# A conditioned mixture of experts on one core: three steps moved in the order of work (GpSimd's second low half, the fifth unit's low product, the turn of the gates)

## Chip, cores and metric

One NeuronCore of one Trainium2 chip. The metric is the device time of one execution in microseconds; the median of three runs is given.

## What is computed

Two sequences (B = 2) of T = 512 tokens with D = 128 features. Cut to what matters:

```python
h = layernorm(x) * ln_g + ln_b                       # over the 128 features
h_norm = (h - h.mean(1)) * rsqrt(h.var(1) + 1e-8)     # over the 512 tokens
gamma, beta = split(mlp(subj_emb[subject_ids]))       # softplus(gamma)
h = h_norm * gamma + beta
probs = softmax(h @ router_w)                         # 8 experts
gates, idx = top_k(probs, 2); gates /= gates.sum()
combine[n, e] = gate of expert e for token n, or 0
hid  = relu(h @ exp_w1[e] + exp_b1[e])                # 128 -> 512, every expert
eout = hid @ exp_w2[e] + exp_b2[e]                    # 512 -> 128
y = x + sum_e eout * combine
out = y with its features turned in pairs by theta and phi
```

## The kernel before

Features lie on the partitions and tokens on the free axis. A *group* is one expert with one sequence (16 groups), a *unit* is a group's quarter of the 512 hidden columns (64 units). The groups go: experts 0, 1, 2 of the first sequence, the same of the second, expert 3 with both, then experts 4 to 7 of the first and 4 to 7 of the second sequence.

Each float32 factor is split in a high part (rounded by a copy to the matmul's type) and a low part (the difference), and each product is three matmuls of 128x512: high by high, low by high, high by low. A unit is:
- TensorE, first product: `high_passes(u)` (w_hi and w_lo with h_hi) and `low_pass(u)` (w_hi with h_lo), into one of four z banks.
- ScalarE, `hidden(u)`: relu with bias into `hid_hi` (L626) and the same again in full into z (L628). In some units VectorE makes the high part by a cast (L882) instead.
- VectorE, `split_unit(u)`: `hid_lo` = z - hid_hi (L884).
- TensorE, `second_product(u)`: w_hi and w_lo with hid_hi, then, once hid_lo is there, w_hi with hid_lo, added up over the four units of a group in one of four o banks.
- VectorE, `weigh_group(g)`: (o + bias) * combine (L909), and GpSimd, `add_group(g)`, adds it to y_sum (L487).
The loop of TensorE at L1162 runs unit u's first product and then the second product of unit u - 3 (`LEAD`); before a first product it waits for `lo_ready` of unit u - 4. Every matmul is recorded at line 994 and every transpose at 997. All engines have their order written out by hand, and semaphores that count hold them together.

What the change touches:

GpSimd's list (L490 on) begins with the split of the weights: `copy_high(e, half)` (L387) rounds one half of an expert's weights, `split_low(e, half)` (L400) makes the low half. Half 0 is the first product's weights, half 1 the second's. It waits there for `xn_by_dve`, the count of normalised token tiles (four of each sequence; L715 on VectorE). Behind that stand the splits of experts 2 to 4, the additions of the groups, the splits of experts 5 to 7, `sine_arguments`, the rotation matrix and the turned weights of expert 7.

TensorE: `fifth_unit` runs unit 4 (expert 1) ahead of the loop, in an o bank, since four z banks hold units 0 to 3. Then the second sequence's tiles are transposed (`transpose_tokens(1, ...)`, each waiting for its tile), then `second_product(0)`.

The gates: VectorE's routing steps end in `combine` (L872). `combine_transpose` on TensorE waits for it, behind unit `COMBINE_T_AT`. ScalarE's `combine_columns` (L637) copies the result out of PSUM behind `hidden(COMBINE_T_AT)`. SyncE stores it to DRAM (L322), waits for the store, and issues eleven loads (L327) that spread each expert's row of gates over the 128 partitions. `weigh_first` (L896, in unit 19 of VectorE's list) is the first to use them, `weigh_group(1)` follows in unit 20. The second product of unit 20 reuses the bank of group 1 and waits for that.

ScalarE's `sines`, behind unit 28, wait for GpSimd's `sine_arguments` and stand in front of `hidden(29)`. VectorE's swap (L953, unit 52) waits until GpSimd has added the first sequence's last group (`y_added` at 12).

Of the kernel before, what the change touches and what calls it, by code (L numbers as in the profile page):

```python
# [14 lines left out]
P = 128  # L15
B = 2
T = 512
TT = T // P
E = 8
FF = 512  # L20
FC = FF // P
# [30 lines left out]
H_AT = 5  # L52
PREFILL = 4
EXP_AT = 12
COMBINE_T_AT = 16
MASKS_AT = 14
SINES_AT = 7 * FC
SWAP_AT = UNITS - 12
# [28 lines left out]
def group_parts(g):  # L87

    if g < GP:
        return g % FIRST, g // FIRST  # L90
    if g >= GL:
        return E - LAST + (g - GL) % LAST, (g - GL) // LAST
    return FIRST + (g - GP) // B, (g - GP) % B


def high_on_dve(u):
    return ROUTED <= u < SCALED - 2 * FC and u % FC == HIGH_BY_DVE


def highs_by_dve(u):  # L100

    return sum(high_on_dve(v) for v in range(u + 1))


def highs_by_act(u):
    return u + 1 - highs_by_dve(u)


def conditioned_experts_kernel(nc, x_tokens, x_features, subject_ids, theta, phi, params, exp_w, out):
# [3 lines left out]
    with ctx:  # L113
        def sb(name, shape, dtype=F32):
            return ctx.enter_context(nc.sbuf_tensor(name, shape, dtype))

        def sem(name):
            return ctx.enter_context(nc.semaphore(name))
# [6 lines left out]
        w_lo = [sb(f"w_lo{e}", [P, 2 * FF], F32R) for e in range(E)]  # L125
        h_all = sb("h_all", [P, B, 2, T // 2])
        h_hi = sb("h_hi", [P, B, 2, T // 2], F32R)
# [118 lines left out]
        xn_by_dve = sem("xn_by_dve")  # L246
# [27 lines left out]
        z_ready = sem("z_ready")  # L274
# [17 lines left out]
        def z_of(u):  # L292

            if u == PREFILL:
                return o_ps[1]
            return z_ps[u if u < PREFILL else (u - 1) % NZ][:, :]
# [49 lines left out]
        def _(pool):  # L346
# [38 lines left out]
            def copy_high(e, half):  # L385
                cols = slice(half * FF, (half + 1) * FF)
                nc.gpsimd.tensor_copy(w_hi[e][:, cols], w_raw[:, e, cols]).then_inc(w_hi_by_pool, 1)  # L387

            def split_low(e, half):

                cols = slice(half * FF, (half + 1) * FF)
                if (e, half) == (0, 1):
                    pool.wait_ge(w_hi_by_act, 1)
                elif (e, half) == (1, 0):
                    pool.wait_ge(w_hi_by_act, 2)
                elif e < 2:
                    pool.wait_ge(w_hi_by_pool, e + 1)
                else:
                    pool.wait_ge(w_hi_by_pool, 2 * e + half - 1)
                nc.gpsimd.tensor_tensor(w_lo[e][:, cols], w_raw[:, e, cols], w_hi[e][:, cols].bitcast(F32),  # L400
                                        ALU.subtract).then_inc(w_lo_ready, 1)
# [90 lines left out]
            copy_high(0, 0)  # L492
            split_low(0, 0)
            split_low(0, 1)
            split_low(1, 0)
            pool.wait_ge(xn_by_dve, B * TT)
            copy_high(1, 1)
            split_low(1, 1)
            split_expert(2)
# [47 lines left out]
        def _(act):  # L547
# [83 lines left out]
            def exponentials():  # L631
                act.wait_ge(shifted_ready, 1)
                nc.scalar.activation(e_prob[:, :, :], shifted[:, :, :], ACT.Exp).then_inc(e_prob_ready, 1)

            def combine_columns():
                act.wait_ge(combine_t_ps, 1)
                nc.scalar.copy(combine_t[:, :], combine_ps[0:E * B * TT, 0:P]).then_inc(combine_t_ready, 1)  # L637
# [7 lines left out]
            for u in range(SCALED):  # L645
# [4 lines left out]
                if u == EXP_AT:  # L650
                    exponentials()
                elif u == COMBINE_T_AT:
                    combine_columns()
# [338 lines left out]
        def _(pe):  # L992
            def mm(o, l, r, start=True, stop=True):
                return nc.tensor.matmul(o, l, r, start=start, stop=stop)  # L994
# [8 lines left out]
            def transpose_tokens(b, tiles):  # L1003
                for t in tiles:
                    pe.wait_ge(xn_by_dve, b * TT + t + 1)
                    m = transposed(xn_t[b][:, t // 2, t % 2 * P:(t % 2 + 1) * P], xn_tok[:, b * TT + t, :])
                    if t % 2 == 1:
                        m.then_inc(xn_t_ready, 1)
# [33 lines left out]
            def high_passes(u):  # L1042

                e, b = group_parts(u // FC)
                if u % FC == 0 and (u < UE or u >= UP and b == 0):
                    pe.wait_ge(w_lo_ready, 2 * e + 1)
                pe.wait_ge(lo_ready, u - NZ + 1 if u > AHEAD_TO else u - NZ)
                if u == UE:
                    pe.wait_ge(h_hi_ready, H_READY[b])
                z = z_of(u)  # L1050
                cols = slice(u % FC * P, (u % FC + 1) * P)
                mm(z, w_hi[e][:, cols], h_hi[:, b], True, False)
                mm(z, w_lo[e][:, cols], h_hi[:, b], False, False)
# [15 lines left out]
            def low_pass(u):  # L1069
                e, b = group_parts(u // FC)  # L1070
                if u in (0, UE):
                    pe.wait_ge(h_lo_ready, b + 1)
                mm(z_of(u), w_hi[e][:, u % FC * P:(u % FC + 1) * P], h_lo[:, b], False, True)\
                    .then_inc(z_ready, 1)

            def fifth_unit():

                e, cols = group_parts(PREFILL // FC)[0], slice(0, P)
                z = z_of(PREFILL)
                pe.wait_ge(h_ready, H_READY[0])  # L1080
                pe.wait_ge(w_hi_by_act, 2)
                mm(z, w_hi[e][:, cols], h_hi[:, 0], True, False)
                mm(z, w_hi[e][:, cols], h_lo[:, 0], False, False)
                pe.wait_ge(w_lo_ready, 2 * e + 1)
                mm(z, w_lo[e][:, cols], h_hi[:, 0], False, True).then_inc(z_ready, 1)

            def second_product(u):

                g, c = u // FC, u % FC
                e, b = group_parts(g)  # L1090
                if c == 0:
                    if g < FIRST or g >= GP and b == 0:
                        pe.wait_ge(w_lo_ready, 2 * e + 2)
                    if g > NO:
                        pe.wait_ge(weighted_ready, g - NO + 1)
                    elif g == NO:
                        pe.wait_ge(first_evacuated, 1)
                        pe.wait_ge(combine_t_ready, 1)
                    elif g == 0:
                        pe.wait_ge(h_ready, H_READY[0])  # L1100
                    elif g == 1:
                        pe.wait_ge(lo_ready, PREFILL + 1)
                    elif g == 2:
                        pe.wait_ge(h_ready, H_READY[1])
                    elif g == 3:
                        pe.wait_ge(logits_turned, 1)
                o = o_ps[g % NO]
                cols = slice(FF + c * P, FF + (c + 1) * P)
                hi, lo = w_hi[e][:, cols], w_lo[e][:, cols]
                if high_on_dve(u):  # L1110
                    pe.wait_ge(hi_by_dve, highs_by_dve(u))
                else:
                    pe.wait_ge(hi_by_act, highs_by_act(u))
                mm(o, hi, hid_hi[u % NH][:, :], c == 0, False)
                mm(o, lo, hid_hi[u % NH][:, :], False, False)
                pe.wait_ge(lo_ready, u + 1)
                mm(o, hi, hid_lo[u % NH][:, :], False, c == FC - 1).then_inc(unit_done, 1)
# [20 lines left out]
            def logits():  # L1138

                pe.wait_ge(router_ready, 3)  # L1140
                pe.wait_ge(h_hi_ready, H_READY[1])
                pe.wait_ge(h_lo_ready, B)
                for q in range(4):
                    for n, h in enumerate((h_hi, h_lo)):
                        tokens = h[:, :, :, :].rearrange("p b n (t q i) -> p (b n t) q i", q=4, i=32)[:, :, q, :]
                        m = mm(logits_ps, router_parts[:, q * P:(q + 1) * P], tokens,
                               (q, n) == (0, 0), (q, n) == (3, 1))
                m.then_inc(logits_ready, 1)
# [10 lines left out]
            fifth_unit()  # L1159
            transpose_tokens(1, range(TT))  # L1160
            second_product(0)
            for u in range(PREFILL + 1, UNITS):  # L1162
                high_passes(u)
                low_pass(u)
                if u == LOGITS_AT:
                    logits()
                if u <= AHEAD_TO:
                    second_product(u - LEAD - 1)
                if u >= AHEAD_TO:
                    if u - LEAD < SCALED:  # L1170
                        second_product(u - LEAD)
                    else:
                        last_product(u - LEAD)
                if u == COMBINE_T_AT:
                    combine_transpose()
# [48 lines left out]
```

## Time and profile before

| | us |
|---|---|
| median of 3 runs | 105.96 |
| lowest, highest | 105.89, 108.97 |
| profiled execution | 106.14 |
| its span in the trace | 104.3 |

Engines in the profiled execution: TensorE matmuls 100.2 us busy, VectorE 80.9, ScalarE 81.3, GpSimd 73.8. Busy matmul time counts overlapping ends, so it says how rarely TensorE is without work and not how fast it is. The granted clock is full in every slice of the page. All times below are microseconds from the start of the span.

### The profile page before, as it was taken

The numbers are of one execution on the slowest core, as the hardware profiler recorded it, in microseconds if no ns is written. First come the engines' busy times: TensorE is split into PE (matmuls) and PEld (weight loads), VectorE is DVE, ScalarE is ACT, GpSimd is POOL, SyncE is SP. The second block draws the span as 40 slices with busy tenths as digits, with TensorE's granted clock in tenths as the row PEclk, the third lists the DMA queues.
The fourth block names the chain that finished last, engine by engine and source line by source line (L and its number), as shares of the span: only waits on it lengthen the run. The fifth ranks groups of instructions, "written<-read, shape, count | busy, mean of one in ns | idle before, by whom it ended". The sixth has DMA issues, their size and how long they took to land.

```text
span 104.3 us, 1602 instructions
## 1 busy us (share of the span) xinstructions
PE 100.2 (96%) x456; PEld 78.9 (76%) x456; DVE 80.9 (78%) x181; ACT 81.3 (78%) x146; POOL 73.8 (71%) x111
## 2 busy tenths in 40 slices
PE   6999899999999999999999999999999999999990
PEld 2354767888887788888888888888888888888980
DVE  1689999998699958987918894959687759979950
ACT  4137899999799889999799969796969699983231
POOL 6879369949600863999789999798998999804310
PEclk9999999999999999999999999999999999999999
DMA  2898999100000038999400000000000000200003
GB/s 76 224 350 241 415 419 366 60 6 0 3 0 0 13 100 257 273 406 423 157 3 0 0 0 3 0 0 0 6 0 0 0 0 0 101 3 0 0 0 101
DMA packets 4232, 10.44 MB, mean 100 GB/s; under 512 B 576, under 2 KB 1408, under 8 KB 4224
## 3 DMA queue, kind: packets, MB, share of 16 engines
q1 hardware_dynamic: 3968, 10.22, 27.6%
q10 hardware_dynamic: 192, 0.13, 0.4%
q0 software_dynamic: 64, 0.00, 0.4%
q8 instruction: 3, 0.05, 0.2%
q14 instruction: 5, 0.04, 0.1%
HBM read 9.80 MB, written 0.56 MB: 99 GB/s over the span
## 4 chain that ended last, share of the span: by engine, by line
PE 85%; DVE 9%; issue 2%; ACT 1%; DVEq 0%
PE z_ps L994 44%; PE o_all L994 41%; DVE hid_lo L884 2%; PE o_all L997 1%; DVE red L828 1%; DVE t_stats L723 1%; DVE mask L831 1%; DVE logits_sb L838 1%; ACT h_hi L573 1%; DVE pick L831 0%; DVE logits_t L836 0%; ACT out_sb L666 0%; ACT out_sb L668 0%; DVE combine L872 0%; DVE t_s L739 0%
## 5 line engine op out<-in xcount | busy, mean ns | idle before, releaser
L884 DVE TENSOR_TENSOR hid_lo<-z_ps,hid_hi 128x512 fp32r<-128x512 f32 x59 | 40.2, 688 | 12.8 <-ACT z_ps L628 12.1
L626 ACT ACTIVATE hid_hi<-z_ps,packed 128x512 fp32r<-128x512 f32 x52 | 36.4, 700 | 8.8 <-PE z_ps L994 5.5
L628 ACT ACTIVATE z_ps<-z_ps,packed 128x512 f32<-128x512 f32 x59 | 39.2, 667 | 0.7
L994 PE MATMUL z_ps<-h_hi,w_hi 128*128 128x512 f32 x63 | 24.2, 392 | 0.4 <-ACT h_hi L573 0.4
L994 PE MATMUL z_ps<-h_hi,w_lo 128*128 128x512 f32 x63 | 24.1, 389 | 0.0
L994 PE MATMUL z_ps<-h_lo,w_hi 128*128 128x512 f32 x63 | 24.1, 389 | 0.0
L994 PE MATMUL o_all<-hid_lo,w_hi 128*128 128x512 f32 x60 | 23.5, 392 | 0.0
L994 PE MATMUL o_all<-hid_hi,w_hi 128*128 128x512 f32 x60 | 23.4, 391 | 0.0
L994 PE MATMUL o_all<-hid_hi,w_lo 128*128 128x512 f32 x60 | 23.3, 389 | 0.0
L400 POOL TENSOR_TENSOR w_lo<-w_raw,w_hi 128x512 fp32r<-128x512 f32 x16 | 20.7, 1291 | 3.0 <-ACT w_hi L606 1.8
L487 POOL TENSOR_TENSOR y_sum<-y_sum,weighted 128x512 f32<-128x512 f32 x14 | 18.1, 1294 | 5.9 <-DVE weighted L896 2.6
L387 POOL CAST w_hi<-w_raw 128x512 fp32r<-128x512 f32 x14 | 8.6, 612 | 8.0 <-DVE combine L872 6.6
L994 PEld LDWEIGHTS z_ps<-h_hi,w_hi 128*128 128x128 f32 x63 | 11.8, 188 | 3.2 <-issue 0.9
L994 PEld LDWEIGHTS z_ps<-h_hi,w_lo 128*128 128x128 f32 x63 | 11.8, 188 | 2.5
L994 PEld LDWEIGHTS z_ps<-h_lo,w_hi 128*128 128x128 f32 x63 | 11.8, 188 | 2.5
L994 PEld LDWEIGHTS o_all<-hid_lo,w_hi 128*128 128x128 f32 x60 | 11.3, 188 | 2.8 <-DVE hid_lo L884 0.5
L994 PEld LDWEIGHTS o_all<-hid_hi,w_lo 128*128 128x128 f32 x60 | 11.3, 188 | 2.3
L994 PEld LDWEIGHTS o_all<-hid_hi,w_hi 128*128 128x128 f32 x60 | 11.3, 188 | 2.3
L909 DVE SCALAR_TENSOR_TENSOR weighted<-o_all,packed,combine_all 128x512 f32<-128x512 f32 x14 | 10.4, 743 | 0.0
L994 PE MATMUL z_ps<-zeros 128*128 128x512 bf16 (+2 forms) x25 | 7.4, 436 | 1.0 <-DVE zeros L801 1.0
L661 ACT ACTIVATE hid_hi<-z_ps 128x512 fp32r<-128x512 f32 x4 | 2.4, 598 | 3.8 <-DVE z_ps L968 3.8
L994 PEld LDWEIGHTS z_ps<-zeros 128*128 128x128 bf16 x25 | 2.3, 112 | 3.5 <-issue 1.7
(167 smaller groups left out, 100.8 us busy)
## 6 DMA issues: line engine op xcount, KB each, us to landing
w_raw<-exp_w_dram SPq DMA_DIRECT2D x8, 512.0 KB, 10.2
combine_all<-combine_dram SPq DMA_DIRECT2D x5, 512.0 KB, 8.7
combine_all<-combine_dram SPq DMA_DIRECT2D x6, 256.0 KB, 4.9
y_sum<-x_features_dram SPq DMA_DIRECT2D x1, 512.0 KB, 9.3
x_tok<-x_tokens_dram SPq DMA_DIRECT2D x2, 128.0 KB, 2.3
x_tok<-x_tokens_dram SPq DMA_DIRECT2D x1, 256.0 KB, 5.2
out_dram<-out_sb SPq DMA_DIRECT2D x1, 256.0 KB, 2.0
packed<-params_dram SPq DMA_DIRECT2D x1, 248.0 KB, 4.3
```

What stands on the lines that cost most here:

```text
L387: nc.gpsimd.tensor_copy(w_hi[e][:, cols], w_raw[:, e, cols]).then_inc(w_hi_by_pool, 1)
L400: nc.gpsimd.tensor_tensor(w_lo[e][:, cols], w_raw[:, e, cols], w_hi[e][:, cols].bitcast(F32), ALU.subtract).then_inc(w_lo_ready, 1)
L487: nc.gpsimd.tensor_tensor(y_sum[:, b, :], y_sum[:, b, :], weighted[g % NT][:, :], ALU.add)\
L573: nc.scalar.activation(out_half, xn_t[0][:, half, :], ACT.Identity, scale=t_s[:, 0, SCALE:SCALE + 1], bias=t_s[:, 0, BIAS:BIAS + 1]).then_ ...
L626: nc.scalar.activation(hid_hi[u % NH][:, :], z_of(u), ACT.Relu, bias=bias)\
L628: nc.scalar.activation(z_of(u), z_of(u), ACT.Relu, bias=bias)\
L661: nc.scalar.activation(hid_hi[u % NH][:, :], z_of(u), ACT.Relu).then_inc(hi_by_act, 1)
L723: n = step(nc.vector.bn_stats(t_stats[:, b, half, :], xn_t[b][:, half, :]))
L828: settle(nc.vector.tensor_reduce(red[:, m, :], src[:, :, :], axis=AX_X, op=op))
L884: nc.vector.tensor_tensor(hid_lo[u % NH][:, :], hid, hid_hi[u % NH][:, :].bitcast(F32), ALU.subtract).then_inc(lo_ready, 1)
L909: nc.vector.scalar_tensor_tensor(weighted[g % NT][:, :], o_ps[g % NO], b2_cols[:, e:e + 1], combine_all[:, e, b * T:(b + 1) * T], ALU.add, ...
L994: return nc.tensor.matmul(o, l, r, start=start, stop=stop)
```

## The change

Three things, in the words of the code: GpSimd waits for seven normalised tiles (three of the second sequence's four) ahead of `split_low(1, 0)`, where it had waited for all eight behind it. The last of the fifth unit's three matmuls, the one with the low weights, is taken out of `fifth_unit` and stands behind `second_product(0)`; since the sum is ended by it, the unit's `z_ready` comes from there. `COMBINE_T_AT` goes from 16 to 17, which moves both `combine_transpose` on TensorE and `combine_columns` on ScalarE one unit back.

```diff
-COMBINE_T_AT = 16
+COMBINE_T_AT = 17
...
             split_low(0, 1)
+            pool.wait_ge(xn_by_dve, B * TT - 1)
             split_low(1, 0)
-            pool.wait_ge(xn_by_dve, B * TT)
             copy_high(1, 1)
...
                 mm(z, w_hi[e][:, cols], h_lo[:, 0], False, False)
+
+            def fifth_unit_low_weights():
+                e = group_parts(PREFILL // FC)[0]
                 pe.wait_ge(w_lo_ready, 2 * e + 1)
-                mm(z, w_lo[e][:, cols], h_hi[:, 0], False, True).then_inc(z_ready, 1)
+                mm(z_of(PREFILL), w_lo[e][:, 0:P], h_hi[:, 0], False, True).then_inc(z_ready, 1)
...
             transpose_tokens(1, range(TT))
             second_product(0)
+            fifth_unit_low_weights()
             for u in range(PREFILL + 1, UNITS):
```

## Rows read from the trace of the kernel before

**Rows 1.** Chain that ended last: shares of the span by engine.

```profile
PE 85%; DVE 9%; issue 2%; ACT 1%; DVEq 0%
```

**Rows 2.** Timeline, TensorE, 13.3 to 16.2. Start, us, engine, line, operation [idle before].

```profile
13.78 0.39 PE L994 MATMUL o_all<-h_lo,w_hi 128*128 128x512 f32 x1
...
14.12 0.19 PEld L994 LDWEIGHTS o_all<-h_hi,w_lo 128*128 128x128 f32 x1 [0.38 <-POOL w_lo L400]
...
14.46 0.84 PE L997 MATMUL o_all<-ident,xn_tok 128*128 128x128 f32 x4
...
15.61 0.46 PE L994 MATMUL o_all<-hid_lo,w_hi 128*128 128x512 f32 x1
...
15.91 0.40 PE L994 MATMUL z_ps<-h_hi,w_hi 128*128 128x512 f32 x1
```

**Rows 3.** The same stretch, other engines; second row: L715's durations, min/median/max.

```profile
12.77 1.29 POOL L400 TENSOR_TENSOR w_lo<-w_raw,w_hi 128x512 fp32r<-128x512 f32 x1 [1.82 <-ACT w_hi L606]
...
L715 DVE TENSOR_SCALAR xn_tok<-x_tok,mean_var,tok_s x8: 333/342/1229, 5.5 to 14.6; 128x128 f32<-128x128 f32 x8
...
12.92 2.00 DVE L715 TENSOR_SCALAR xn_tok<-x_tok,mean_var,tok_s 128x128 f32<-128x128 f32 x4
...
13.66 0.65 ACT L628 ACTIVATE z_ps<-z_ps,packed 128x512 f32<-128x512 f32 x1
...
14.84 0.68 DVE L884 TENSOR_TENSOR hid_lo<-z_ps,hid_hi 128x512 fp32r<-128x512 f32 x1
```

**Rows 4.** Timeline, 33.5 to 36: the turn of the gates.

```profile
33.58 0.69 ACT L626 ACTIVATE hid_hi<-z_ps,packed 128x512 fp32r<-128x512 f32 x1
...
33.83 0.39 PE L994 MATMUL o_all<-hid_lo,w_hi 128*128 128x512 f32 x1
...
34.31 0.11 PEld L997 LDWEIGHTS o_all<-ident,combine 128*64 128x64 f32 x1 [0.52 <-DVE combine L872]
34.31 0.30 PE L997 MATMUL o_all<-ident,combine 128*64 128x128 f32 x1
...
34.68 0.39 PE L994 MATMUL z_ps<-h_hi,w_lo 128*128 128x512 f32 x1
...
34.73 0.26 ACT L637 COPY combine_t<-o_all 64x128 f32<-64x128 f32 x1
...
35.34 0.69 ACT L626 ACTIVATE hid_hi<-z_ps,packed 128x512 fp32r<-128x512 f32 x1 [0.34 <-PE z_ps L994]
```

**Rows 5.** Timeline, VectorE and GpSimd, 39 to 41.

```profile
39.35 0.69 DVE L884 TENSOR_TENSOR hid_lo<-z_ps,hid_hi 128x512 fp32r<-128x512 f32 x1 [0.67 <-ACT z_ps L628]
40.08 0.69 DVE L896 TENSOR_TENSOR weighted<-weighted,combine_all 128x512 f32<-128x512 f32 x1
...
40.85 2.73 POOL L487 TENSOR_TENSOR y_sum<-y_sum,weighted 128x512 f32<-128x512 f32 x2 [2.62 <-DVE weighted L896]
```

**Rows 6.** Timeline: weigh_group(1), and the second product of unit 20.

```profile
41.32 0.74 DVE L909 SCALAR_TENSOR_TENSOR weighted<-o_all,packed,combine_all 128x512 f32<-128x512 f32 x1
...
43.32 0.39 PE L994 MATMUL o_all<-hid_hi,w_hi 128*128 128x512 f32 x1
```

**Rows 7.** Timeline: the sine, and hid_lo of units 30 and 31.

```profile
52.74 0.20 POOL L430 TENSOR_SCALAR ang<-ang 128x4 f32<-128x4 f32 x1
...
52.97 0.20 ACT L642 ACTIVATE ang<-ang 128x4 f32<-128x4 f32 x1
...
55.59 0.69 DVE L884 TENSOR_TENSOR hid_lo<-z_ps,hid_hi 128x512 fp32r<-128x512 f32 x1 [0.47 <-ACT z_ps L628]
...
57.57 1.89 DVE L884 TENSOR_TENSOR hid_lo<-z_ps,hid_hi 128x512 fp32r<-128x512 f32 x3
...
58.73 0.39 PE L994 MATMUL o_all<-hid_lo,w_hi 128*128 128x512 f32 x1
```

**Rows 8.** Who waited for whom: us in total, times, longest.

```profile
DVE swapped L953 <- POOL y_sum L487: 1.3, 1, 1.3
```

**Rows 9.** Timeline: hid_lo of unit 53 and the matmul that reads it.

```profile
87.20 0.68 DVE L884 TENSOR_TENSOR hid_lo<-z_ps,hid_hi 128x512 fp32r<-128x512 f32 x1
...
88.65 0.39 PE L994 MATMUL o_all<-hid_lo,w_hi 128*128 128x512 f32 x1
```

## The prediction, made before the change was run

> **What bounds the kernel now.** I read the chain of work that ended last first: 85% of the span is TensorE [rows 1], and the list in order of time (189 pieces) shows that from 10.71 us on it is matmuls almost without a break. Two units whose 22 steps lie between them, the third matmuls of the second products of units 31 and 53, start at 58.73 and 88.65 us [rows 7, 9]: 29.92 / 22 = 1.36 us for six matmuls, 0.227 us each. So the kernel takes what TensorE's first matmul waits for, plus the matmuls, plus the few places where they wait. A change of order can win only those places, and can lose only by making new ones. I therefore read the timeline of TensorE at the two places that the diff touches, and then followed each edit through ScalarE, VectorE and GpSimd until it meets TensorE again.
>
> **Edit 1 and 2: the low weights of expert 1.** Of the fifth unit, the high product with h_lo starts at 13.78; the weight load of the low product sits idle 0.38 us for GpSimd's w_lo, and goes at 14.12 instead of 13.78 + 0.23 = 14.01 [rows 2]: 0.11 us lost. Behind it stand four transposes (14.46), the second product of unit 0, whose last matmul is at 15.61, and unit 5 at 15.91. VectorE's side of the same stretch is the bigger loss. A normalisation of 128x128 takes 0.34 us in the middle, but the longest of the eight takes 1229 ns; it is the first of the four of the second sequence and begins at 12.92, just behind GpSimd's subtraction (12.77, 1.29 us, to 14.06), and the four end at 14.92 [rows 3]. The subtraction keeps VectorE out. That delays the eighth tile's transpose and hid_lo of unit 0, which starts at 14.84 though ScalarE's relu was done at 13.66 + 0.65 = 14.31.
>
> The Trainium skill (SBUF — State Buffer, Who interferes with whom) says that a VectorE instruction in a two-port mode and a GpSimd instruction exclude each other for the whole instruction, and that issue order decides who blocks; the 1229 ns agree.
>
> After the change the normalisations run free. The other three take 2.00 - 1.23 = 0.77 us behind the long one, some 0.26 us apart. So they start at 12.92, 13.17, 13.43 and 13.68 and end at 13.25 to 14.01. GpSimd is let go by the seventh tile, the third of the four, at 13.76, starts between 13.83 and 14.05 and has w_lo at 15.12 to 15.34. hid_lo of unit 0 starts when the relu is done: 14.35 to 15.03. TensorE goes from the h_lo product (13.78) straight to the transposes. Four of them took 0.84 us with a wait among them, and two matmuls are 0.45 us, so by 14.01 + 0.84 + 0.45 = 15.30 at the latest, and by 15.0 where the wait is gone, it stands at the third matmul of unit 0; I take it that hid_lo still sets that one. Its lag behind hid_lo is today 15.61 - (14.84 + 0.68) = 0.09, so 15.12. A matmul behind such a late one came 0.30 later, 15.61 to 15.91 [rows 2]: the moved low product at 15.42 (w_lo is there in either case), unit 5 at 15.65 instead of 15.91. **A = 0.26 us won.** Bounds: 0.11 if hid_lo finds VectorE no freer than now, 0.48 if neither wait shows. The waiting GpSimd has the other half of expert 1 (a copy of 0.61 and a subtraction of 1.3 us) and expert 2 behind it. That half is ready by 15.34 + 1.9 = 17.3; its first reader is the second product of unit 4, three and a half units of 1.36 us behind unit 5's start at 15.65, at 20.4. Three microseconds cover a delay of 0.3, so it costs nothing. The fifth unit's z is finished 1.3 us later, but ScalarE has units 1 to 3 in front of it, 1.15 us each (below), begun no earlier than 14.31: it gets there at 17.7 or later, so nothing.
>
> **Edit 3 on TensorE.** The transpose that stands behind unit 16 waits for combine, VectorE's last routing step: its weight load sat idle 0.52 us and goes at 34.31; from the matmul at 33.83 to the second one of unit 17 at 34.68 are 0.85 us [rows 4], where two steps of 0.227 would be. Of the 0.39 us over that, the transpose itself keeps up to 0.17 (four of them took 0.84 us to the end of the last, which a single one of 0.30 shares [rows 2, 4]). **B = 0.22 us won**, between 0.2 and 0.33. Both together would be 0.48 us.
>
> **Edit 3 behind TensorE: where it comes back.** The same constant moves ScalarE's copy of the transposed gates from behind unit 16 to behind unit 17. The copy starts 1.15 us after its unit's first relu (33.58 to 34.73). Unit 17's relu waits for TensorE and began at 35.34 [rows 4], 0.66 us behind the start of that unit's second matmul (34.68). After the change unit 17's second matmul is at 33.83 - A + 2 x 0.227 = 34.02, the relu at 34.68, the copy at 35.83: **D = 1.10 us later** than 34.73 (in general 1.36 - A). Everything behind the copy is a chain of transfers: SyncE stores the gates, waits, and sends eleven broadcast loads; GpSimd's and VectorE's first use is weigh_first. Is it waiting for them today? After hid_lo of unit 19 (39.35) VectorE could go 0.60 later, as in the three hid_lo of 1.89 us ((1.89 - 0.69) / 2 [rows 7]); it goes at 40.08, 0.73 later [rows 5]. So the load is what releases it by about 0.1 us, and weigh_first moves by the full D: to 41.18. GpSimd, which had sat idle 2.62 us for it, starts its first addition at 41.95 instead of 40.85.
>
> VectorE has slack for this; GpSimd has not. From 40.85 until it releases VectorE's swap [rows 8] the timeline of GpSimd shows additions, splits, sine arguments, rotation and turned weights without one wait for another engine. So D stays in it for some 45 us, and these are the places where its lateness meets TensorE:
> - Second product of unit 20 waits for weigh_group(1), 41.32 + 0.74 = 42.06, and starts at 43.32 [rows 6]. With D: 42.06 + 1.10 + 0.09 = 43.25, where TensorE would be at 43.32 - 0.48 = 42.84. A stall of 0.41; 0.07 is left of the gain.
> - The sine arguments end at 52.74 + 0.20 = 52.94, and ScalarE's sine starts at 52.97 [rows 7]: it waits for GpSimd already, with all relus behind it. The relus move by D, hid_lo of unit 30 with them (55.59 was released by ScalarE), and VectorE is packed from there through weigh_group(6) and its own high half to hid_lo of unit 31, the first of three from 57.57, to 57.57 + 0.69 = 58.26. Its matmul is at 58.73: slack 58.73 - 58.26 - 0.09 = **0.38**. Net: D - 0.38 = 1.10 - 0.38 = **0.72 us later than before.**
> - VectorE's swap waits for y_sum from GpSimd [rows 8]; behind it hid_lo of unit 53 ends at 87.20 + 0.68 = 87.88, read at 88.65 [rows 9]: slack 0.68, D - 0.68 = 0.42. TensorE is 0.72 late by then, so no further stall.
> Behind that GpSimd waits for VectorE's weighted groups again, by more than D, and has caught up; the tail moves with TensorE.
>
> **Sum.** Span 104.3 + 0.72 = 105.0. The profiled execution took 106.14; the same 1.8 us around the span make it 106.86. Over the median of 105.96 the step gives 106.68, and I take 106.7: slower by 0.7%, which is no change at 2%, about the size that a measurement of this kernel can tell.
>
> **Rivals.**
> - *The lateness is absorbed.* GpSimd or ScalarE makes up D before 58 us, and the 0.48 us stay: 105.48. For it: the slacks are differences of a few tenths taken from one execution, and only 0.03 us speaks for the sine's wait. Against it: no idle time on GpSimd between 40.85 and the sine.
> - *The eighth tile is caught* (slower than before by the most). The seventh tile's signal reaches GpSimd at 13.83, 0.15 us after the eighth has started; if the subtraction gets the port first, the eighth ends as the fifth does now, 0.09 after it: 15.21. Then its transpose, hid_lo (15.13 to 15.81) and unit 5 at about 16.43: A = -0.52, D = 1.88, net +1.50, 107.5. It decides as soon as the eighth tile takes longer than 0.6 us. Against it: today the subtraction had a start of 0.15 us over the tile, and here the tile has it over the subtraction.
>   By the rule on issue order (the Trainium skill, SBUF — State Buffer, Who interferes with whom) the eighth tile would hold the port and GpSimd wait to about 14.05, which is inside the sum above.
> - *Only the swap binds.* If ScalarE isn't really held by the sine, or VectorE packs closer at 57 us, what is left is D - 0.68 = +0.42: 106.4.
> - *The gates' load isn't what weigh_first waits for.* Then part of D disappears; between the first and the third.
>
> **How the numbers follow.** Forecast 0.5; only the swap 0.15; absorbed 0.18; eighth tile 0.12; something else 0.05. The likeliest case has its own range, A from 0.11 to 0.48 giving 0.98 - A = 0.50 to 0.87, so with a tenth of spread 106.3 to 107.0. The whole range takes in the absorbed case and leaves out the eighth tile: 105.4 to 107.2. No case reaches 2% (2.1 us) on either side alone: faster 0.01, same 0.96, slower 0.03.
>
> **What would show it.** (1) Four xn_tok normalisations of 0.33 us, the low product of the fifth unit behind unit 0's third matmul, unit 5 at 15.6 to 15.7. (2) No weight load waiting for combine; the transpose about 1.1 us later without a wait. (3) ScalarE's copy near 35.8, weigh_first near 41.2 with VectorE idle ahead of it, GpSimd's first addition near 41.9. (4) A wait of TensorE in front of unit 20's second product; then waits for hid_lo between 56 and 60 us, and ScalarE idle in front of its sine; the swap near 87.3. I am wrong if TensorE runs through 56 to 60 us without a wait, if GpSimd's last sine step isn't about a microsecond later, or if an xn_tok normalisation still takes over a microsecond.

## The result, and the profile of the changed kernel

Timed in turn with the kernel before, the changed kernel takes 107.16 us against 106.06 (medians of six executions each): a ratio of 1.0097, with a 95% interval from 1.0072 to 1.0122. By the ratio it is slower by about 1.0 us, where the prediction had 0.7. The profiled execution has a span of 105.4 us, against 104.3.

The share of the chain of work that ended last, by engine, already says what happened; the row of before is [rows 1].

```profile
PE 72%; POOL 10%; DMA 5%; DVE 4%; ACT 3%; issue 3%; POOLq 0%; DVEq 0%
```

TensorE had 85% of it, with nothing of GpSimd or of a transfer among the engines named. Now a tenth is GpSimd and a twentieth DMA: a stretch has appeared in which TensorE isn't what the end waits for.

The timeline at the first place of the change, 13 to 16 us (start, duration, engine, line, operation, idle before it), and VectorE's line 715 with its shortest, median and longest duration, first for all eight tiles and then for the four of the second sequence; they answer to [rows 2, 3].

```profile
13.00 1.12 DVE L715 TENSOR_SCALAR xn_tok<-x_tok,mean_var,tok_s 128x128 f32<-128x128 f32 x4
...
13.93 1.33 POOL L400 TENSOR_TENSOR w_lo<-w_raw,w_hi 128x512 fp32r<-128x512 f32 x1 [2.90 <-DVE xn_tok L715]
14.10 0.60 PE L997 MATMUL o_all<-ident,xn_tok 128*128 128x128 f32 x4
...
14.42 0.69 DVE L884 TENSOR_TENSOR hid_lo<-z_ps,hid_hi 128x512 fp32r<-128x512 f32 x1 [0.31 <-ACT z_ps L628]
...
15.16 0.19 PEld L994 LDWEIGHTS o_all<-hid_lo,w_hi 128*128 128x128 f32 x1 [0.43 <-DVE hid_lo L884]
15.17 0.50 PE L994 MATMUL o_all<-hid_lo,w_hi 128*128 128x512 f32 x1
...
15.51 0.40 PE L994 MATMUL o_all<-h_hi,w_lo 128*128 128x512 f32 x1
...
15.75 0.40 PE L994 MATMUL z_ps<-h_hi,w_hi 128*128 128x512 f32 x1
```

```profile
L715 DVE TENSOR_SCALAR xn_tok<-x_tok,mean_var,tok_s x8: 337/340/439, 5.5 to 13.8; 128x128 f32<-128x128 f32 x8
...
L715 DVE TENSOR_SCALAR xn_tok<-x_tok,mean_var,tok_s x4: 337/340/345, 13.0 to 13.8; 128x128 f32<-128x128 f32 x4
```

No normalisation takes over a microsecond any more (the 439 ns is a tile of the first sequence; the eighth takes 340), hid_lo of unit 0 starts as soon as ScalarE's relu is done, and unit 5 starts at 15.75 instead of 15.91, though this execution's first expert matmul was 0.08 us later (10.79 against 10.71). The gain is there.

The same view around the turn of the gates, to hold against [rows 4].

```profile
33.69 0.39 PE L994 MATMUL o_all<-hid_lo,w_hi 128*128 128x512 f32 x1
...
33.84 0.28 DVE L872 TENSOR_TENSOR combine<-gates,red 128x64 f32<-128x64 f32 x1
...
35.05 0.11 PEld L997 LDWEIGHTS o_all<-ident,combine 128*64 128x64 f32 x1
...
35.28 0.27 PE L997 MATMUL o_all<-ident,combine 128*64 128x128 f32 x1
...
35.95 0.26 ACT L637 COPY combine_t<-o_all 64x128 f32<-64x128 f32 x1
```

The wait for combine is gone, and the copy is at 35.95 instead of 34.73, 1.22 us later. Combine itself was ready at 33.84 + 0.28 = 34.12, so the gates now lie for 0.93 us before their weight load. What hangs on the copy, in the same view (before: [rows 5, 6]):

```profile
41.40 0.69 DVE L896 TENSOR_TENSOR weighted<-weighted,combine_all 128x512 f32<-128x512 f32 x1 [1.80 <-DMA combine_all<-combine_dram]
...
42.17 2.72 POOL L487 TENSOR_TENSOR y_sum<-y_sum,weighted 128x512 f32<-128x512 f32 x2 [4.06 <-DVE weighted L896]
...
42.61 0.74 DVE L909 SCALAR_TENSOR_TENSOR weighted<-o_all,packed,combine_all 128x512 f32<-128x512 f32 x1
...
43.41 0.50 PE L994 MATMUL o_all<-hid_hi,w_hi 128*128 128x512 f32 x1 [0.36 <-DVE weighted L909]
```

VectorE now waits 1.80 us for the gates' load, GpSimd begins adding 1.32 us later, and TensorE waits in front of the second product of unit 20. Then the sine and the stretch behind it, against [rows 7]:

```profile
54.06 0.20 POOL L430 TENSOR_SCALAR ang<-ang 128x4 f32<-128x4 f32 x1
...
54.30 0.20 ACT L642 ACTIVATE ang<-ang 128x4 f32<-128x4 f32 x1 [1.18 <-POOL ang L430]
...
56.50 0.19 PEld L994 LDWEIGHTS o_all<-hid_lo,w_hi 128*128 128x128 f32 x1 [0.49 <-DVE hid_lo L884]
...
58.90 1.89 DVE L884 TENSOR_TENSOR hid_lo<-z_ps,hid_hi 128x512 fp32r<-128x512 f32 x3
...
59.64 0.19 PEld L994 LDWEIGHTS o_all<-hid_lo,w_hi 128*128 128x128 f32 x1 [0.43 <-DVE hid_lo L884]
59.64 0.50 PE L994 MATMUL o_all<-hid_lo,w_hi 128*128 128x512 f32 x1
...
59.98 0.40 PE L994 MATMUL z_ps<-h_hi,w_hi 128*128 128x512 f32 x1
```

ScalarE sits idle 1.18 us with its table loaded, because the last step of the arguments ends only at 54.26; all relus behind it are late, and TensorE waits for hid_lo of units 29 (56.50) and 31 (59.64). At the tail, the waits between engines have

```profile
DVE swapped L953 <- POOL y_sum L487: 1.6, 1, 1.6
```

where [rows 8] had 1.3, and no matmul waits behind it.

To see where the time went I subtracted, unit by unit, the start of the weight load of the third matmul of its second product in one timeline from that in the other. Minus is TensorE ahead of before. Units between those shown stay within 0.1 us of the value to their left.

| unit | 0 | 1 | 2 | 5 | 7 | 14 | 15 | 20 | 29 | 31 | 32 to the end |
|---|---|---|---|---|---|---|---|---|---|---|---|
| after minus before, us | -0.41 | -0.34 | -0.25 | -0.12 | -0.15 | -0.55 | -0.44 | +0.20 | +0.71 | +1.13 | +1.03 |

The 0.11 us between units 14 and 15 are the transpose, which now stands there. TensorE is ahead until 42 us, and loses it in three places, at units 20, 29 and 31. Nothing changes after 60 us. I call this table the ledger below, and a change from one unit to the next a jump. Two things are to be kept in mind with it. At unit 31 the weight load started 0.22 us ahead of its matmul in the kernel before (58.51 and 58.73), and starts together with it now that it waits for hid_lo (59.64), so a unit that waits shows about 0.1 us more than stays behind it (1.13 at unit 31, 1.03 after it). And the ledger holds how late an execution began: the first expert matmul is at 10.71 us in the kernel before, and where another execution's differs, it is said. The profiled executions of experiments 1, 3, 4 and 9 are slow ones, whose first expert matmuls come 2.8 to 2.9 us late, with over a microsecond more by unit 0 in 3 and 9, so their ledgers are read only by the jumps from unit 5 on.

### The profile page after: what moved, and what is told of

The parts are those of the page before. It is cut to its first block, busy times and chain, and to the rows that moved or that the text cites. A ratio compares the mean times of both kernels' runs of the same rounds, so it can differ in the third digit from the quotient of the medians.

```text
span 105.4 us, 1603 instructions
## 1 busy us (share of the span) xinstructions
PE 100.8 (96%) x456; PEld 78.9 (75%) x456; DVE 79.6 (76%) x181; ACT 81.2 (77%) x146; POOL 73.8 (70%) x111
## 4 chain that ended last, share of the span: by engine, by line
PE 72%; POOL 10%; DMA 5%; DVE 4%; ACT 3%; issue 3%; POOLq 0%; DVEq 0%
PE z_ps L994 37%; PE o_all L994 35%; POOL y_sum L487 5%; DMA combine_all<-combine_dram 3%; DMA combine_dram<-combine_t 2%; POOL w_lo L400 2%; ACT hid_hi L626 1%; POOL w_hi L387 1%; DVE t_stats L723 1%; PE o_all L997 1%; DVE weighted L896 1%; DVE hid_lo L884 1%; ACT z_ps L628 1%; ACT h_hi L573 1%; ACT out_sb L666 0%
```

## The experiments

My theory: edits 1 and 2 win a quarter of a microsecond; the turn a unit later wins as much on TensorE and loses several times as much through the chain copy, load, weigh_first, GpSimd, sine, hid_lo of unit 31, of which 0.38 us is slack (what hid_lo of unit 31 could be late in the kernel before without TensorE waiting for it). The rivals: that the first place of the change loses something too, that GpSimd's lateness isn't what holds the sine, and that the loss is a general one of a busier VectorE.

**1. The first two edits alone.**

```diff
-COMBINE_T_AT = 17
+COMBINE_T_AT = 16
```

> The change without its third part: the turn of the gates stands behind unit 16 again. Theory (the gates' lateness costs the time): TensorE keeps the 0.15 us lead that it has over the kernel before from unit 7 on in the changed kernel's trace, nothing is late behind it, so 106.06 - 0.15 = 105.9 us. ScalarE's copy of the gates at about 34.6, GpSimd's first addition at about 40.7, no wait of TensorE for hid_lo near units 29 and 31. Rival (the moved low product or the freed port costs something of its own, which the third part only hides): 106.5 or more.

Measured: ratio to the kernel before 0.9978 (0.9957 to 0.9998). In its ledger nothing over 0.05 us follows unit 5. The first two edits are worth about 0.2 us by themselves, and nothing later takes it back.

**2. The turn alone**: the kernel before, with `COMBINE_T_AT = 17`.

```diff
-COMBINE_T_AT = 16
+COMBINE_T_AT = 17
```

> The third part alone on the kernel before. Theory: without the 0.14 us lead the copy of the gates comes 1.36 us later than before, the load as much and perhaps 0.1 more; GpSimd's first addition is 1.4 us late, the sine too, and the third matmul of unit 31 is 1.4 - 0.38 = 1.0 us late: 107.1 us, up to 107.2. Rival (the lateness needs all three parts, or the saved wait for combine of 0.2 us counts): 105.8 to 106.3.

Measured: 1.0099 (1.0069 to 1.0128), the whole loss. Its rows in the timeline:

```profile
36.16 0.26 ACT L637 COPY combine_t<-o_all 64x128 f32<-64x128 f32 x1
...
41.35 0.69 DVE L896 TENSOR_TENSOR weighted<-weighted,combine_all 128x512 f32<-128x512 f32 x1 [1.50 <-DMA combine_all<-combine_dram]
...
54.24 0.21 ACT L642 ACTIVATE ang<-ang 128x4 f32<-128x4 f32 x1 [1.22 <-POOL ang L430]
```

Its ledger: +0.06 at the start (its first expert matmul is as late), -0.34 at unit 14, -0.22 at 15, +0.15 at 20, +0.65 at 29, +1.07 at 31, +0.97 to the end: the jumps of the changed kernel at the same units. So the loss is edit 3's, and needs nothing of the other two. By D = 1.36 - A the changed kernel should still be the better of the two by A, some 0.2%. The ratios, 1.0099 here and 1.0097 there, don't show that, and intervals of 0.25% to either side don't exclude it. In the two profiled executions the load chain from the copy to weigh_first (its start less the copy's) took 5.19 us here and 5.45 there, which is as much as A; whether that is chance I can't tell from one execution of each.

**3. The changed kernel, with the sine's arguments ahead of the additions.** GpSimd computes them while it would wait for the gates.

```diff
             split_expert(4)
+            sine_arguments()
             add_group(0)
...
             add_group(3)
-            sine_arguments()
```

> The changed kernel with GpSimd's sine arguments (2.9 us in the trace) moved ahead of its first addition, into the 4.06 us in which it waits for the first weighted group. Theory: the sine no longer waits for GpSimd, the waits at units 29 and 31 go, and only the one in front of unit 20's second product stays, where TensorE stood 0.20 to 0.26 us behind the kernel before: 106.06 + 0.25 = 106.3 us. Rival (GpSimd's lateness acts through something else, its additions or the swap): 107.0 to 107.2, with waits of TensorE elsewhere.

Measured: 1.0000 (0.9982 to 1.0018), 0.97% better than the changed kernel by the two ratios. In its ledger the jump at unit 20 stays (0.43 from unit 15 to it, where the changed kernel has 0.64), those at units 29 and 31 are gone, and ScalarE doesn't wait for its sine. The third and largest term of the prediction is thereby a wait for the sine's arguments. It came out 0.24% better than expected, and the interval leaves the expected time out; the load chain from the copy to weigh_first took 5.25 us in it against 5.45 in the changed kernel, which is 0.20 of the 0.25 us. The rival of a busier VectorE falls as well: it is busy for 79.6 us in the changed kernel and for 80.9 in the kernel before.

**4. The turn in the middle of unit 17**: behind its low pass, ahead of unit 14's second product, and on ScalarE ahead of unit 17's relus.

```diff
             for u in range(SCALED):
+                if u == COMBINE_T_AT:
+                    combine_columns()
                 hidden(u)
...
-                elif u == COMBINE_T_AT:
-                    combine_columns()
...
                 low_pass(u)
+                if u == COMBINE_T_AT:
+                    combine_transpose()
...
-                if u == COMBINE_T_AT:
-                    combine_transpose()
```

> The changed kernel with the turn in the middle of unit 17: TensorE's transpose between the unit's first product and the second product of unit 14, ScalarE's copy ahead of the unit's relus instead of behind them. Theory: combine is there (34.1), so TensorE doesn't wait, and the copy comes at about 34.9, 0.2 us behind the kernel before; GpSimd is 0.2 to 0.3 us late, less than the slack of 0.38, so both gains stay, 0.14 and 0.2 to 0.27: 105.7 us. Rival (any lateness of the gates costs, or the copy ahead of the relus costs ScalarE's row): 106.1 or more.

Measured: 0.9985 (0.9962 to 1.0008). The interval holds the time expected and the rival's too, so the time decides nothing; the ledger does, and one step of mine was wrong. It gains 0.28 us at unit 14 and is 0.27 worse at unit 31, of which 0.18 stay lost, with ScalarE still 0.58 us idle in front of the sine. The slack of 0.38 is TensorE's at its old pace: a TensorE that is ahead by 0.3 has 0.3 less of it. As long as unit 31 waits, the gates' chain sets its time. The third matmul of unit 31 starts 5.34 us after the first sine in all four executions in which it waits (54.30 and 59.64 in the changed kernel, 54.24 and 59.58 in experiment 2, 55.90 and 61.24 here, 53.48 and 58.82 in experiment 7), and 5.76 us after it in the kernel before, where it doesn't. So what TensorE gains ahead of it is lost again as far as it goes beyond this slack, and only an earlier sine helps.

**5. Both: the turn mid-unit and the sine's arguments early.** The diff of experiment 4 with that of experiment 3:

```diff
                 low_pass(u)
+                if u == COMBINE_T_AT:
+                    combine_transpose()
...
             split_expert(4)
+            sine_arguments()
             add_group(0)
```

> The changed kernel with the turn in the middle of unit 17 and with the sine arguments ahead of GpSimd's first addition. Theory: the gates aren't late and the sine can't hold ScalarE, so TensorE keeps the lead of the first two parts (0.15) and the saved wait for combine (0.2 to 0.3): 0.4 under the kernel before, ratio 0.996. Rival (another limit stands behind the two that were found, such as the swap, whose slack is 0.68): ratio 0.998 to 1.0 and a wait of TensorE that isn't at units 20, 29 or 31.

Measured: 0.9952 (0.9929 to 0.9974), better than both kernels. The timeline:

```profile
34.66 0.27 PE L997 MATMUL o_all<-ident,combine 128*64 128x128 f32 x1
...
34.96 0.26 ACT L637 COPY combine_t<-o_all 64x128 f32<-64x128 f32 x1 [0.23 <-PE o_all L997]
...
40.14 0.72 DVE L896 TENSOR_TENSOR weighted<-weighted,combine_all 128x512 f32<-128x512 f32 x1 [0.46 <-DMA combine_all<-combine_dram]
...
51.21 1.28 ACT L642 ACT_TABLE_LOAD   x1
...
52.51 0.20 ACT L642 ACTIVATE ang<-ang 128x4 f32<-128x4 f32 x1
```

The copy is a microsecond earlier than in the changed kernel, and the sine follows its table load without a wait. The ledger is -0.37 from unit 14 to the end, with no jump at 20, 29 or 31. This execution's first expert matmul was 0.16 us late (10.87), so TensorE has won 0.52 us, the gain of both places; the ratio makes it 0.51.

**6. The sine's arguments early in the kernel before**, with `COMBINE_T_AT` at 16.

```diff
+            sine_arguments()
             add_group(0)
...
-            sine_arguments()
```

> The kernel before with only the sine arguments moved ahead of GpSimd's first addition. Theory: in the kernel before the sine's wait is shorter than TensorE's slack at units 29 and 31, so nothing is won: ratio 1.000, within 0.15%. The GpSimd idle time of 2.62 us is a little shorter than the 2.9 us of the arguments, so the first addition may be 0.3 us late, which has no reader near. Rival (less work behind the gates is a gain of its own, so that the run with it in the changed kernel said nothing about the sine): ratio 0.997 or less.

Measured: 1.0004 (0.9982 to 1.0026), with a flat ledger (-0.09 to -0.15 all through, and the first expert matmul 0.13 us early). Where the gates are on time, the order on GpSimd is worth nothing: experiment 3's gain was the wait's.

**7. One tile fewer: GpSimd waits for six.** The first two edits, with `COMBINE_T_AT` at 16.

```diff
-            pool.wait_ge(xn_by_dve, B * TT - 1)
+            pool.wait_ge(xn_by_dve, B * TT - 2)
```

> The first two parts of the change, but GpSimd waits for six tiles (two of the second sequence) instead of seven; the turn stays behind unit 16. Theory (issue order decides who holds the port): GpSimd's subtraction starts at about 13.6, just ahead of the eighth tile at 13.76, which then lasts over 1 us, to about 15.0; hid_lo of unit 0 starts near 14.95, unit 5's first matmul at about 16.2 instead of 15.7: ratio to the kernel before 1.002 to 1.003. Rival (the port isn't what stretched the tile): all four tiles 0.34 us and the time of the run with seven tiles, ratio 0.998.

Measured: 1.0004 (0.9985 to 1.0023), less than the 1.002 to 1.003 expected, though the interval reaches into it. Timeline, and line 715:

```profile
12.86 2.07 DVE L715 TENSOR_SCALAR xn_tok<-x_tok,mean_var,tok_s 128x128 f32<-128x128 f32 x4
...
13.54 1.31 POOL L400 TENSOR_TENSOR w_lo<-w_raw,w_hi 128x512 fp32r<-128x512 f32 x1 [2.64 <-DVE xn_tok L715]
...
14.85 0.68 DVE L884 TENSOR_TENSOR hid_lo<-z_ps,hid_hi 128x512 fp32r<-128x512 f32 x1
...
14.99 0.33 PE L997 MATMUL o_all<-ident,xn_tok 128*128 128x128 f32 x1 [0.51 <-DVE xn_tok L715]
...
16.15 0.39 PE L994 MATMUL z_ps<-h_hi,w_hi 128*128 128x512 f32 x1
```

```profile
L715 DVE TENSOR_SCALAR xn_tok<-x_tok,mean_var,tok_s x8: 338/340/1298, 5.7 to 13.6; 128x128 f32<-128x128 f32 x8
```

With one tile less to wait for, the subtraction (13.54) gets in ahead of the eighth tile (13.63), and that tile takes 1298 ns. So with seven awaited the tiles are free and with six the last is caught, and the rival of the caught eighth tile was a real thing one step away. Unit 5 is 0.24 us late for it, though, and the ledger has that back by unit 5's own second product (+0.03). The execution's first expert matmul was 0.05 us early. Later in it the second load of the gates was late (VectorE waited 0.50 us for it at 41.94), the sine 0.5 us late with it, and the ledger goes from +0.04 to +0.31 at unit 31 and +0.22 behind it: lateness beyond the slack, with the turn where it was.

**8. The wait alone**: seven tiles, and the low product left in `fifth_unit`.

```diff
             split_low(0, 1)
+            pool.wait_ge(xn_by_dve, B * TT - 1)
             split_low(1, 0)
-            pool.wait_ge(xn_by_dve, B * TT)
```

> The first part alone: GpSimd waits for seven tiles ahead of the low half of expert 1; the fifth unit's low product stays in front of the transposes, the turn behind unit 16. Theory: w_lo is ready at about 15.2, TensorE waits for it with the transposes and the second product of unit 0 behind it, and unit 5 starts at 16.9 to 17.1 instead of 15.91: 1.0 to 1.1 us lost for good, ratio 1.010. Rival (slack behind unit 5 takes it up): ratio under 1.004.

Measured: 1.0053 (1.0033 to 1.0074), half of what I expected. Timeline:

```profile
15.07 0.50 PE L994 MATMUL o_all<-h_hi,w_lo 128*128 128x512 f32 x1 [1.03 <-POOL w_lo L400]
...
15.41 0.60 PE L997 MATMUL o_all<-ident,xn_tok 128*128 128x128 f32 x4
...
16.31 0.40 PE L994 MATMUL o_all<-hid_lo,w_hi 128*128 128x512 f32 x1
...
16.55 0.39 PE L994 MATMUL z_ps<-h_hi,w_hi 128*128 128x512 f32 x1
```

The wait of 1.03 us is there, but hid_lo of unit 0, done at 14.89, costs nothing behind it, nor do the transposes: unit 5 is 0.64 late (16.55 against 15.91), the end 0.45. As this execution's first expert matmul was 0.14 us early (10.57), that is 0.78 and 0.59, and the ratio makes it 0.56. I had added the new wait without taking off those that it covers. Edit 1 needs edit 2: one loses 0.5%, both win 0.2%.

**9. The low product alone**, taken out of `fifth_unit` as in the change, GpSimd and the turn as before.

```diff
             second_product(0)
+            fifth_unit_low_weights()
```

> The second part alone: the fifth unit's low product behind the second product of unit 0, GpSimd's wait as before. Theory: the normalisation is caught again (over 1.2 us), hid_lo of unit 0 starts at 14.84 as before, its matmul at 15.61, the low product at 15.9 and unit 5 at 16.15 instead of 15.91: 0.2 us lost or less, ratio 1.001 to 1.002. So the two parts pay only together. Rival (the second part pays alone, the first adds nothing): 0.998.

Measured: 0.9987 (0.9966 to 1.0007). The interval holds the rival's value and not mine, and no change as well. A tile of 1216 ns is in it as in the kernel before. Whether edit 2 alone is worth something stays open.

**10. The changed kernel with the sine a group later.**

```diff
-SINES_AT = 7 * FC
+SINES_AT = 8 * FC
```

> The changed kernel with ScalarE's sines behind unit 32 instead of unit 28; GpSimd's list is untouched. Theory (GpSimd stays 1.3 us late, and the sine is only the first place where TensorE meets it): ScalarE no longer waits, the waits at units 29 and 31 go, but the lateness lives on to the swap, where it exceeds the slack of 0.68: third matmul of unit 53 some 0.67 us behind the kernel before. Ratio 1.006, between the changed kernel (1.010) and the one with the sine arguments moved on GpSimd (1.000). Rival (moving the sine arguments helped because GpSimd had less to do at 50 us, whoever waits): no gain here, ratio 1.010. Other rival (nothing else binds): 1.000 to 1.002.

Measured: 1.0056 (1.0035 to 1.0077). Timeline:

```profile
57.15 1.28 ACT L642 ACT_TABLE_LOAD   x1
...
58.44 0.20 ACT L642 ACTIVATE ang<-ang 128x4 f32<-128x4 f32 x1
...
87.48 0.01 DVE L953 LOAD_MASK_SELECT swapped<-y_sum  x1 [2.43 <-POOL y_sum L487]
87.48 0.73 DVE L953 STREAM_SHUFFLE swapped<-y_sum 128x512 f32<-128x512 f32 x1
...
88.50 0.68 DVE L884 TENSOR_TENSOR hid_lo<-z_ps,hid_hi 128x512 fp32r<-128x512 f32 x1
```

Taken out of the way at 54 us, GpSimd's lateness goes on for 30 us more without a trace in the ledger (+0.13 from unit 20's stall to unit 52), and lands at the next place where somebody waits for it: the swap, where the ledger jumps to +0.80 at unit 53 and stays at +0.71 (its first expert matmul was 0.07 us late). Hid_lo of unit 53 is 1.30 us late (88.50 against 87.20); less the slack of 0.68 that is 0.62, and 0.1 more for the matmul behind it. This is the third entry of the prediction's list, seen alone.

**11. Experiment 5 without the first two edits.** Against experiment 5:

```diff
-            pool.wait_ge(xn_by_dve, B * TT - 1)
             split_low(1, 0)
+            pool.wait_ge(xn_by_dve, B * TT)
...
-            fifth_unit_low_weights()
```

> The kernel before with the turn in the middle of unit 17 and the sine arguments ahead of GpSimd's first addition, without the first two parts of the change. Theory: only the saved wait for combine counts, 0.2 to 0.3 us, and the first two parts are worth the rest: ratio 0.9975, against 0.9952 with them. Rival (the 0.5 us all come from the middle of the unit and the sine): 0.995 to 0.996.

Measured: 0.9978 (0.9954 to 1.0003). The ledger steps from +0.13 (the first expert matmul was 0.15 us late) to -0.16 at unit 14 and stays. By the middles of the intervals, each of the two places has about half of experiment 5's gain.

## Why the prediction came out as it did

The path was the predicted one, and the sum was 0.3 us too small. 107.16 us lies above the range of the likeliest case (106.3 to 107.0) and 0.04 under the top of the whole range; 0.10 of it is the kernel before, whose median was 106.06 this time and not 105.96. Term by term:

- **Edits 1 and 2 (A, predicted 0.26 us).** The sequence was as told: four tiles of 337 to 345 ns, subtraction at 13.93, hid_lo at 14.42, w_lo and its product behind unit 0. Unit 5 moved from 15.91 to 15.75; less the 0.08 by which the execution began late that is 0.24. At unit 7 it is 0.15 + 0.08 = 0.23, though TensorE had been 0.41 ahead at unit 0. In between a weight load waited 0.24 us for a hid_lo that was only 0.12 us earlier than before (20.95 against 21.07). Experiment 1 gives 0.22% of 106 us, 0.23.
- **The transpose (B, predicted 0.22).** From -0.15 to -0.44 is 0.29 us, within the bounds of 0.2 and 0.33.
- **D (predicted 1.10).** The copy was 1.22 late. The rule 1.36 - A holds with the A that counts at unit 17, which is 0.15 and not 0.26, the late start of 0.08 taken in. It holds in experiment 2 as well: A = -0.06 there, and the copy is 1.43 late.
- **The gates' load is what weigh_first waits for: shown.** VectorE waited 1.80 us for it (experiment 2: 1.50). The load chain took 5.45 us instead of 5.35, so GpSimd was 1.32 late where D alone would make it 1.22. This term, which I held constant, was mis-sized by 0.10.
- **The stall at unit 20 (predicted 0.41, net -0.07).** The start moved from 43.32 to 43.41, net +0.09; weigh_group(1) was 1.29 late (42.61 against 41.32) where D had been 1.10, which is the copy's and the load's excess.
- **The sine and the slack of 0.38: shown.** The sine is 1.33 late, the first of the three hid_lo 1.33 (58.90 against 57.57), the matmul 0.91 (59.64 against 58.73): 1.33 - 0.38 - 0.04, as the matmul comes 0.05 us behind its hid_lo where the prediction had 0.09. I had named units 30 and 31; 0.45 us of it (0.26 at unit 28, 0.71 at 29) appears already at unit 29, whose own relu is the first behind the sine. It doesn't add to the sum, since unit 31 decides.
- **The follower.** The matmul behind the late one (the follower) came 0.34 us after it instead of 0.227, as at 15.61 to 15.91 in [rows 2]. I used that for A and not here: 0.1 more.
- **The swap (slack 0.68, no further stall).** As said: no wait of TensorE, and experiment 10 shows the place by itself.

Sum: 0.72 predicted; 0.11 for the A that counts (0.08 of it the late start of this execution), 0.10 for the load, 0.07 for the follower less the lag of hid_lo's matmul (0.11 - 0.04) make 1.00, and the ledger ends at +1.03. The three err to the same side. They are sizes; the chain of waits is the one that the prediction told, but for unit 29 in the place of unit 30. That the ledger's 1.03 us and the ratio's agree so well is partly luck, as the ledger has one execution's late start and one execution's load in it.

Of the rivals, *absorbed* falls, as nothing on GpSimd or ScalarE made up D; *the eighth tile* falls (340 ns), and experiment 7 shows how near it was; *only the swap* falls for this kernel and is what experiment 10 is; *the load isn't waited for* falls by the 1.80 us. The prediction took the slack from the times of the kernel before and counted no gain on top of it, and that was right. My expectation of experiment 4 added the two, and was wrong: a gain on TensorE ahead of a hard wait shortens the slack by itself.

The Trainium skill (SBUF — State Buffer, Who interferes with whom) says that issue order, not the kind of operation, decides who blocks. The traces agree on both sides of one count: with seven tiles awaited the eighth started 0.16 us ahead of the subtraction and took 340 ns, with six it started 0.09 us behind it and took 1298 ns. The engine that came second didn't lose alike, though: the subtraction behind the tile took 1.33 us instead of 1.29, only 0.04 more, while 0.18 us of its span lie beside the tile.

## What to carry to other kernels

Before moving a small step to where its engine no longer waits for it, follow what it releases: here 0.29 us won on TensorE made a small transfer 1.2 us late, and GpSimd, which ran without a wait for 45 us, carried that to the first place where somebody waited for it. Look for a spot in the middle of the unit instead (experiment 5: the transpose 0.6 us earlier within the same unit), and put work that nobody can delay ahead of what waits for a transfer. And count a slack from the engine that has it: what speeds that engine up ahead of the wait takes the slack away.

## What the runs showed of the hardware that wasn't expected

The load chain of the gates, from ScalarE's copy to VectorE's first use (one store of 64x128 values, then the loads that spread them), isn't constant: 5.35 us before, 5.45 in the changed kernel, and between 5.18 and 5.39 in the nine experiments whose profiles put the first use down to the load, by starts in the timelines. The spread of 0.27 us isn't small against a slack of 0.38.

In experiment 11 GpSimd was 1.8 us earlier at the tail than in the kernel before (84.28 against 86.12 for its line 474), and met VectorE's swap. Its timeline:

```profile
84.28 1.56 POOL L474 TENSOR_SCALAR bias_part<-combine_all,packed 128x512 f32<-128x512 f32 x1
...
85.30 0.82 DVE L956 TENSOR_SCALAR turned<-y_sum,feat 128x512 f32<-128x512 f32 x1
...
85.93 1.35 POOL L475 TENSOR_TENSOR y_sum<-y_sum,bias_part 128x512 f32<-128x512 f32 x1
...
86.64 1.18 DVE L961 SCALAR_TENSOR_TENSOR out_sb<-swapped,feat,turned 128x512 f32<-128x512 f32 x1
```

In the changed kernel VectorE's two took 0.47 and 0.74 us, and GpSimd's 1.63 and 1.87: there GpSimd's second was the one to be stretched. In that second pair GpSimd started first here (85.93 against 86.64), and in the changed kernel VectorE did (89.15 against 89.19). In the first pair GpSimd started first in both, and yet VectorE's took 0.82 us in one and 0.47 in the other, so the order of the two starts alone doesn't tell it; what does stays open. The ledger didn't move for it here.
